# A transformer block on eight cores: the resonance threshold as key rows, stack evictions of the second attention on VectorE, and a new order

## The chip, the cores and the metric

The kernel runs on the 8 cores of one Trainium2 chip, 4 of the 32 sequences on each, and no core waits for another. The metric is device time in microseconds of the slowest core. In a core TensorE (PE; its weight loads are shown apart as PEld) multiplies, VectorE (DVE), ScalarE (ACT) and GpSimd (POOL) work on the results, and SyncE (SP) issues the transfers. TensorE's clock is granted at one of two levels, 1.2 or 2.4 GHz; the profile gives it as a share of the full one.

## The reference

For x of 32 sequences x 256 tokens x 128 channels, and a layer norm ahead of each part:

```python
x = x + 0.5 * L0_ffn(layernorm(x))      # router of 3 layers, top 2 of 8 experts, capacity 40
x = x + L0_attn(layernorm(x))           # 16 heads of 8, 4 key heads, window of 128 each side, softmax
x = x + 0.5 * L0_ffn(layernorm(x))
x = x + 0.5 * L1_ffn(layernorm(x))      # silu(x Wg) * (x Wu) Wd, hidden 384
x = x + L1_attn(layernorm(x))           # the "resonance" attention, below
x = x + 0.5 * L1_ffn(layernorm(x))
```

The second attention has no softmax. Per head of 8 channels, with q and k of unit length:

```python
align = einsum('bhqd,bhkd->bhqk', q, k)
resonance = 0.5 + 0.5 * tanh((align - 0.27) * 15.0)        # = sigmoid(30 * (align - 0.27))
modulation = resonance * gate_q[..., :, None] * gate_k[..., None, :]
fused = einsum('bhqk,bhkd->bhqd', modulation, v)
```

## The kernel before

Each core holds 4 sequences, called streams 0 to 3, wholly in on-chip memory. Every part of the model is a chain of steps per stream (`stats`, `norm`, `norm_t`, `router1`, four `router2`, ... `gate_up`, `down`), and each engine has a function of the step's name for what it does in it. The steps of the four streams are interleaved by `MERGE`, three strings of digits: each digit says which stream takes its next step (4 is the preparing of weights). The three strings are three parts of the program, with the two expert rounds (`experts`, all streams at once) between them. `schedule()` expands them to one list `STEPS`, and every engine runs through this list in order. So an engine that waits in one step holds up all its later steps. `bank_plan` gives each step's results banks of PSUM in the same order; an engine waits for a full bank with `wait_full`, TensorE for a free one with `wait_free`.

`EXTRA` puts filler matmuls (`constants_matmuls`, 128x512 of ones, line 935 before) ahead of chosen steps on TensorE. Their results are overwritten. 99 of them run before: 21 in the first part, 27 in the second, 51 in the third.

The second attention (step names `norm_t2`, `qkv1`, `unit`, `split1`, `stack1_t`, `gate_t`, `resonance`, `project1`): `qkv1` computes q and k; twelve small GpSimd operations (three Newton steps) find the lengths; `unit` scales; ScalarE and VectorE split each number into a high part of reduced precision and the rest, and write them to `qs` and `ks`, where every head has 32 columns: 24 used (high, high, low for q; high, low, high for k; `USED`) and 8 of padding, which GpSimd fills with zeros in `add_bias`. `stack1_t` transposes them with 16 matmuls (L544) into four banks, and four copies bring these to `qT` and `kT`: two on ScalarE (L1149), two on VectorE (L1575). Then come 8 units per stream: scores (four matmuls of 24 rows, L910), one sigmoid of 128x1024 on ScalarE (L1106) with scale 30 and a bias from a small tile, `resonance_bias` = -8.1, and values (four matmuls, L927) two units later. ScalarE needs another function table at the first sigmoid.

The gated layer: per stream three chunks, each a tanh on ScalarE (L1121) and two multiplies on VectorE (L1620, L1626), one after the other; then `down` (L846). The layer norm's inverse square root is a power on GpSimd (L1240). At the start the router weights arrive in pieces, and ScalarE and VectorE (L1420) split them into two halves, for which `router2` of stream 0 waits.

## Time and profile before

| | |
|---|---|
| median of 3 runs | 339.3 us (338.53 to 351.26) |
| profiled execution, own time | 340.51 us |
| its span on the slowest core (core 0) | 338.7 us |
| spans of the eight cores | 334.0 to 338.7 us |
| busy in the span, core 0 | PE 317.1, PEld 250.3, DVE 215.0, ACT 185.9, POOL 97.7 us |
| filler matmuls (L935) | 99 |

The time of an execution is 1.8 us longer than its span. A busy TensorE is not one at full rate: a matmul counts from its start to its modelled end, and several overlap. The spans differ between cores although all run the same program, so the list of cores and the windows of granted clock are to be read beside the busy times.

### The profile page before, as it was taken

What the parts mean: (1) busy time and instruction counts of PE and PEld (TensorE: products, weight loads), DVE (VectorE), ACT (ScalarE), POOL (GpSimd) and SP (SyncE); (2) the same over time, 40 slices, a digit from 0 to 9 for tenths busy, and PEclk for the clock granted to TensorE, in tenths of its full rate; (3) what the DMA queues carried; (4) which work ended last, traced back from release to release, by engine and by line L of the source; (5) the groups of instructions that cost most, each with busy time, mean ns of one, the idle gap of its engine ahead of it and who ended that gap; (6) DMA issues with size and microseconds to landing.
All of it is one profiled execution on the core that took longest, in us unless ns stands there. A gap on an engine that the chain in (4) does not pass through costs nothing.

```text
span 338.7 us, 6870 instructions; the slowest of 8 cores (334.0 to 338.7 us)
## 1 busy us (share of the span) xinstructions
PE 317.1 (94%) x2547; PEld 250.3 (74%) x2547; DVE 215.0 (63%) x625; ACT 185.9 (55%) x392; POOL 97.7 (29%) x225
## 2 busy tenths in 40 slices
PE   5599998998799999999999999999999899999995
PEld 3499996997765454555799978999878486665695
DVE  3747578347888868534666778336877556344685
ACT  2536432335656474888745423262255878889731
POOL 4010016002520232535201135001168753731000
PEclk9879999999999999999999999999999789999999
DMA  7991000000000000000000000000000000000001
GB/s 136 349 309 69 3 0 2 1 2 1 2 0 0 2 3 0 2 0 2 2 1 2 2 0 2 0 2 2 0 2 0 3 0 3 2 1 2 2 15 49
DMA packets 2049, 8.25 MB, mean 24 GB/s; under 512 B 224, under 2 KB 992, under 8 KB 1760
## 3 DMA queue, kind: packets, MB, share of 16 engines
q1 hardware_dynamic: 2016, 7.81, 7.6%
q8 instruction: 21, 0.34, 0.4%
q14 instruction: 12, 0.10, 0.1%
HBM read 7.28 MB, written 0.52 MB: 23 GB/s over the span
## 4 chain that ended last, share of the span: by engine, by line
PE 79%; DVE 11%; ACT 4%; issue 3%; POOL 1%; DVEq 0%; ACTq 0%; POOLq 0%
PE psum L556 7%; PE psum L559 6%; PE psum L557 6%; PE psum L935 6%; PE psum L657 5%; PE psum L669 5%; PE psum L927 5%; PE psum L795 5%; PE psum L741 4%; PE psum L779 4%; PE psum L544 3%; PE psum L910 3%; PE psum L536 3%; DVE big_r L1589 3%; PE psum L696 3%
## 5 line engine op out<-in xcount | busy, mean ns | idle before, releaser
L1240 POOL TENSOR_TENSOR rstd<-var_eps,minus_half 128x2 f32<-128x2 f32 (+1 forms) x24 | 18.2, 762 | 113.7 <-DVE var_eps L1363 113.6
L1589 DVE TENSOR_REDUCE big_r<-psum 128x4 fp32r<-128x1024 f32 x32 | 38.0, 1222 | 11.9 <-PE psum L748 11.7
L935 PE MATMUL psum<-ones_r 128*128 128x512 f32 x99 | 37.3, 455 | 4.9 <-POOL expert_no L1233 3.9
L556 PE MATMUL psum<-big_r,rW_halves 128*128 128x256 f32 x128 | 37.8, 296 | 2.2 <-issue 2.2
L559 PE MATMUL psum<-big_r,rW_halves 128*128 128x256 f32 x128 | 36.8, 288 | 0.0
L557 PE MATMUL psum<-big_r,rW_halves 128*128 128x256 f32 x128 | 36.8, 288 | 0.0
L556 PEld LDWEIGHTS psum<-big_r,rW_halves 128*128 128x128 f32 x128 | 25.2, 197 | 2.8 <-issue 2.8
L557 PEld LDWEIGHTS psum<-big_r,rW_halves 128*128 128x128 f32 x128 | 25.2, 197 | 0.0
L559 PEld LDWEIGHTS psum<-big_r,rW_halves 128*128 128x128 f32 x128 | 25.2, 197 | 0.0
L935 PEld LDWEIGHTS psum<-ones_r 128*128 128x128 f32 x99 | 18.3, 202 | 9.2 <-POOL expert_no L1233 3.9
L1382 DVE TENSOR_SCALAR xn<-x,mean_var,rstd 128x128 f32<-128x128 f32 x48 | 18.6, 486 | 9.9 <-POOL rstd L1240 9.9
L741 PE MATMUL psum<-kT_r,qT_r 128*128 128x512 f32 x64 | 22.9, 440 | 0.4 <-DVE big_r L1589 0.3
L1055 ACT ACTIVATE hid<-psum,w_small 128x160 f32<-128x160 f32 x32 | 10.0, 394 | 22.4 <-PE psum L657 22.4
L657 PE MATMUL psum<-kT,w_expert 128*128 128x160 f32 x128 | 19.5, 300 | 1.2 <-issue 1.2
L1547 DVE SCALAR_TENSOR_TENSOR x<-psum,x 128x256 f32<-128x256 f32 x24 | 10.1, 422 | 14.7 <-PE psum L819 8.7
L657 PEld LDWEIGHTS psum<-kT,w_expert 128*128 128x128 f32 x128 | 18.0, 190 | 1.9 <-issue 1.0
L669 PE MATMUL psum<-hid,w_expert 128*128 128x160 f32 x128 | 19.3, 299 | 0.0
L1021 ACT ACTIVATE hid<-psum,w_small 128x256 f32<-128x256 f32 x16 | 7.6, 474 | 20.7 <-PE psum L559 20.6
L1121 ACT ACTIVATE hid<-psum 128x256 f32<-128x256 f32 x24 | 9.1, 384 | 16.9 <-DVE hid L1620 11.7
L1527 DVE TENSOR_SCALAR hid<-psum,w_small 128x160 f32<-128x160 f32 x32 | 10.1, 376 | 12.6 <-PE psum L657 12.6
L669 PEld LDWEIGHTS psum<-hid,w_expert 128*128 128x128 f32 x128 | 18.0, 190 | 0.0
L544 PE MATMUL psum<-ident_r,big_r 128*128 128x128 f32 x136 | 17.6, 277 | 0.3 <-issue 0.2
(218 smaller groups left out, 832.3 us busy)
## 6 DMA issues: line engine op xcount, KB each, us to landing
w_expert<-w_expert_dram SPq DMA_DIRECT2D x2, 2048.0 KB, 19.9
kT<-w_router_dram SPq DMA_DIRECT2D x2, 512.0 KB, 10.4
qT<-w_quantised_dram SPq DMA_DIRECT2D x1, 576.0 KB, 22.3
w_dense<-w_dense_dram SPq DMA_DIRECT2D x1, 544.0 KB, 22.4
out_dram<-x SPq DMA_DIRECT2D x4, 128.0 KB, 1.7
x<-x_dram SPq DMA_DIRECT2D x1, 384.0 KB, 6.2
kT<-w_router_dram SPq DMA_DIRECT2D x1, 256.0 KB, 3.6
x<-x_dram SPq DMA_DIRECT2D x1, 128.0 KB, 2.7
```

The source lines that it names most:

```text
L544: last = pe.matmul(cols(step, s, n, i, t * P, (t + 1) * P), src(t), ident_r[:, :], start=(t == 0), stop=True, skip_group_check=True)
L556: pe.matmul(o, weights[0], high, start=start, stop=False)
L557: pe.matmul(o, weights[1], high, start=False, stop=False)
L559: return pe.matmul(o, weights[0], low, start=False, stop=stop)
L657: last = pe.matmul(expert_hidden(s, n, i, c), W["eW1"][:, i, c * P:(c + 1) * P], slotT[:, i, :, :].rearrange("p b c -> p (b c)"), start=Tr ...
L669: last = pe.matmul(cols("experts", s, n, e // EG, e % EG * SLOT4, (e % EG + 1) * SLOT4), W["eW2"][:, e, c, :], hh[:, e, c, :], start=(c == ...
L741: pe.matmul(cols("row_max", s, n, 0, g // 2 * PSF, (g // 2 + 1) * PSF), qT[s][:, m, t * P:(t + 1) * P], kT[s][:, g:g + 2, b * SEQ:(b + 1) ...
L795: last = pe.matmul(cols(*sums, jp * SEQ, (jp + 1) * SEQ)[c * PART:(c + 1) * PART, :], vv, pr[:, c, :], start=(u == 0), stop=True, skip_gro ...
L935: pe.matmul(out, ones_r[:, :], ones_r[:, None, :].to_broadcast([P, PSF // P, P]), start=True, stop=True, skip_group_check=True)
L1240: pool.tensor_tensor(rstd[s][:, 0:rows, :], var_eps[s][:, 0:rows, :], minus_half[:, 0:rows, :], ALU.pow) \
L1382: dve.tensor_scalar(dst[s][:, t, :], x[s][:, t, :], mean_var[s][:, t, 0:1], rstd[s][:, row, t:t + 1], ALU.subtract, ALU.mult) \
L1589: dve.tensor_reduce(qs[s][:, t, 4 * m:4 * m + 4, USED:USED + 1], cols("row_max", s, n, 0, 0, 2 * PSF).rearrange("p (g k) -> p g k", g=KV), ...
```

## The change

Three things change. First, the threshold 0.27 leaves the sigmoid's bias and goes into the score matmuls: three of the eight padding columns of `ks` hold minus the parts of 0.27 (three parts, each exact in the reduced precision), the padding of `qs` holds ones, and the score matmuls take 27 rows (`BIASED`) instead of 24. GpSimd fills the paddings with five memsets per stream instead of two. Second, all four copies of `stack1_t` are VectorE's. Third, `MERGE`, `AT_START` and `EXTRA` have new values: 113 fillers, 22 in the first part (three of them at the very start, as soon as the tile of ones is written), 28 in the second, 63 in the third.

```diff
-AT_START = 0
-EXTRA = {("norm_t", 0, 0): 7, ("router1", 0, 0): 1, ("norm_t", 3, 0): 6, ("logits_sum", 2, 0): 1,
+AT_START = 3
+EXTRA = {("router1", 0, 0): 1, ("norm_t", 3, 0): 8, ("router2", 0, 0): 5, ("prefix", 2, 0): 2,
...
+THRESHOLD_PARTS = (0.26953125, 491 / 2 ** 20, THRESHOLD - 0.26953125 - 491 / 2 ** 20)
+BIASED = 3 * HD + len(THRESHOLD_PARTS)
...
-                            rows = slice(r * PART, r * PART + USED)
+                            rows = slice(r * PART, r * PART + BIASED)
...
-                def stack1_t(s, n):
-
-                    copy_stacks("stack1_t", s, n, 0, qT, n)
-                    copy_stacks("stack1_t", s, n, 2, kT, n)
-
...
-                    "resonance": lambda s, n: attend("resonance", s, n, ACT.Sigmoid, 2 * SHARP, resonance_bias[:, 0:1]),
+                    "resonance": lambda s, n: attend("resonance", s, n, ACT.Sigmoid, 2 * SHARP, 0.0),
...
-                    pool.memset(qs[s][:, :, :, USED:PART].bitcast(F32), 0.0).then_inc(pads_set[s], 1)
-                    pool.memset(ks[s][:, :, :, USED:PART].bitcast(F32), 0.0).then_inc(pads_set[s], 1)
+                    pool.memset(qs[s][:, :, :, USED:PART].bitcast(F32), 1.0).then_inc(pads_set[s], 1)
+                    for i, part in enumerate(THRESHOLD_PARTS):
+                        pool.memset(ks[s][:, :, :, USED + i:USED + i + 1].bitcast(F32), -part) \
+                            .then_inc(pads_set[s], 1)
+                    pool.memset(ks[s][:, :, :, BIASED:PART].bitcast(F32), 0.0).then_inc(pads_set[s], 1)
...
-                    copy_stacks("stack1_t", s, n, 1, qT, n)
-                    copy_stacks("stack1_t", s, n, 3, kT, n)
+                    for i in range(4):
+                        copy_stacks("stack1_t", s, n, i, (qT, kT)[i // 2], n)
```

Line numbers of the changed kernel differ by up to three from those before (L935 is L937 there, L910 is L912, L544 is L546).

TensorE at the start, between `router1` of stream 0 and the first `router2`; the fillers are the `ones_r` rows, and the two transposes are stream 3's. Before:

```order
L559 MATMUL psum<-shareT_r,rW_halves 128x256
L935 MATMUL psum<-ones_r 128x512 x6
L536 MATMUL psum<-ident,xn 128x128 x2
L556 MATMUL psum<-big_r,rW_halves 128x256
L557 MATMUL psum<-big_r,rW_halves 128x256
L559 MATMUL psum<-big_r,rW_halves 128x256
```

Now, at the same place on TensorE:

```order
L561 MATMUL psum<-shareT_r,rW_halves 128x256
L937 MATMUL psum<-ones_r 128x512 x8
L538 MATMUL psum<-ident,xn 128x128 x2
L937 MATMUL psum<-ones_r 128x512 x5
L558 MATMUL psum<-big_r,rW_halves 128x256
L559 MATMUL psum<-big_r,rW_halves 128x256
L561 MATMUL psum<-big_r,rW_halves 128x256
```

Two fillers more stand ahead of the transposes and five new ones behind them.

TensorE around the first units of the second attention, those of stream 1: the stack of 16 (`ident_r`), a combine of stream 2 (six `eo,shareT`), the gate transpose, scores (`qT_r,kT_r`) and values (32x256). Before:

```order
L871 MATMUL psum<-w_gates,shareT 128x32 x2
L544 MATMUL psum<-ident_r,big_r 128x128 x16
L696 MATMUL psum<-eo,shareT 128x128 x6
L536 MATMUL psum<-ident,xn 128x128 x2
L910 MATMUL psum<-qT_r,kT_r 128x256 x8
L935 MATMUL psum<-ones_r 128x512 x2
L910 MATMUL psum<-qT_r,kT_r 128x256 x4
L927 MATMUL psum<-probs,w_expert 32x256 x4
```

Now, at the same place on TensorE:

```order
L873 MATMUL psum<-w_gates,shareT 128x32 x2
L937 MATMUL psum<-ones_r 128x512 x4
L546 MATMUL psum<-ident_r,big_r 128x128 x16
L937 MATMUL psum<-ones_r 128x512 x2
L698 MATMUL psum<-eo,shareT 128x128 x6
L538 MATMUL psum<-ident,xn 128x128 x2
L912 MATMUL psum<-qT_r,kT_r 128x256 x4
L937 MATMUL psum<-ones_r 128x512 x2
L912 MATMUL psum<-qT_r,kT_r 128x256 x4
L937 MATMUL psum<-ones_r 128x512
L912 MATMUL psum<-qT_r,kT_r 128x256 x4
L929 MATMUL psum<-probs,w_expert 32x256 x4
```

Four fillers stand ahead of the stack and two ahead of the combine that had none, and three instead of two among the first scores.

TensorE in the last gated layer, with the stream in the tile's number (`big0` is stream 0's input of `down`, `xn2` stream 2's normalised tile). Before, after the last matmuls of stream 3's `gate_up`:

```order
L559 MATMUL psum<-shareT_r,up_halves 128x256
L846 MATMUL psum<-down_f,big0 128x128 x6
L846 MATMUL psum<-down_f,big3 128x128 x6
L536 MATMUL psum<-ident,xn2 128x128 x2
L556 MATMUL psum<-xnT_r1,gate_halves 128x256
L557 MATMUL psum<-xnT_r1,gate_halves 128x256
```

Now, after stream 0's `gate_up` and stream 2's `project1`:

```order
L821 MATMUL psum<-w_dense,shareT 128x128 x2
L937 MATMUL psum<-ones_r 128x512 x6
L538 MATMUL psum<-ident,xn3 128x128 x2
L848 MATMUL psum<-down_f,big0 128x128 x6
L937 MATMUL psum<-ones_r 128x512
L848 MATMUL psum<-down_f,big1 128x128 x6
L538 MATMUL psum<-ident,xn2 128x128 x2
L558 MATMUL psum<-xnT_r3,gate_halves 128x256
```

The gated layers ran for streams 0, 3, 1, 2 and run for streams 1, 0, 3, 2 now, with seven fillers and two `down` steps between the second and the third.

## Rows read from the trace of the kernel before

**Rows 1.** List of cores: span and mean granted TensorE clock of each.

```profile
core 0: 338.7 us, clock 0.979
core 1: 334.0 us, clock 1.000
```

**Rows 2.** Page, part 1: busy us, share of the span, instructions of each engine.

```profile
PE 317.1 (94%) x2547; PEld 250.3 (74%) x2547; DVE 215.0 (63%) x625; ACT 185.9 (55%) x392; POOL 97.7 (29%) x225
```

**Rows 3.** Windows, core 0: length, busy PE, PEld, DVE, ACT, POOL, clock, DMA share, GB/s.

```profile
16.00:20.00 4.00, 4.00 (x21) 4.00 (x21) 3.05 (x17) 0.47 (x1) 1.18 (x2) 0.50 1.01 303
265.00:270.00 5.00, 3.95 (x35) 1.65 (x36) 2.40 (x9) 4.10 (x5) 3.53 (x6) 0.63 0.02 5
300.00:325.00 25.00, 24.99 (x271) 16.57 (x268) 14.39 (x48) 19.84 (x26) 3.73 (x9) 1.00 0.01 1
```

**Rows 4.** Timeline of TensorE at the start, core 0; the last row is core 1's.

```profile
9.58 1.56 PE L935 MATMUL psum<-ones_r 128*128 128x512 f32 x6
12.31 0.59 PE L536 MATMUL psum<-ident,xn 128*128 128x128 f32 x2 [1.17 <-DVE xn L1382]
15.13 0.55 PE L556 MATMUL psum<-big_r,rW_halves 128*128 128x256 f32 x1 [2.24 <-issue]
...
20.39 0.35 PE L556 MATMUL psum<-big_r,rW_halves 128*128 128x256 f32 x1
...
20.70 0.28 PE L559 MATMUL psum<-big_r,rW_halves 128*128 128x256 f32 x1
...
14.29 0.36 PE L556 MATMUL psum<-big_r,rW_halves 128*128 128x256 f32 x1 [0.85 <-issue]
```

**Rows 5.** Timeline of VectorE at the start, core 0: splitting the second router weight.

```profile
13.81 2.51 DVE L1420 TENSOR_TENSOR rW_halves<-kT,rW_halves 128x1024 fp32r<-128x1024 f32 x2 [1.30 <-ACT rW_halves L996]
```

**Rows 6.** Timeline of TensorE: first combine after the second experts, core 0, then core 1.

```profile
228.01 2.92 PE L696 MATMUL psum<-eo,shareT 128*128 128x128 f32 x24
...
225.07 2.92 PE L696 MATMUL psum<-eo,shareT 128*128 128x128 f32 x24
```

**Rows 7.** Groups by line, ScalarE: count, busy us, mean ns of one, idle before and releaser.

```profile
L1106 ACT ACTIVATE hid<-psum,resonance_bias 128x1024 f32<-128x1024 f32 x12 | 13.2, 1112 | 0.5 <-PE psum L910 0.5
L1106 ACT ACTIVATE hid<-psum 128x1024 f32<-128x1024 f32 x12 | 12.3, 1024 | 4.0 <-PE psum L779 4.0
L1149 ACT ACTIVATE qT_r<-psum 128x512 fp32r<-128x512 f32 x20 | 11.2, 596 | 3.4 <-PE psum L544 3.2
```

**Rows 8.** Line 1575, VectorE's stack copies: min/median/max ns, first and last start.

```profile
L1575 DVE CAST qT_r<-psum x4: 682/691/692, 260.9 to 301.1; 128x512 fp32r<-128x512 f32 x4
```

**Rows 9.** Timeline around the first sigmoids, core 0: ScalarE, ScalarE, TensorE.

```profile
263.22 1.28 ACT L1106 ACT_TABLE_LOAD   x1
264.52 1.11 ACT L1106 ACTIVATE probs<-psum,resonance_bias 128x1024 f32<-128x1024 f32 x1
...
265.78 0.64 PE L927 MATMUL psum<-probs,w_expert 128*32 128x256 f32 x8 [1.29 <-ACT probs L1106]
```

**Rows 10.** Waits of the weight loads, 262 to 325 us: total us, times, longest.

```profile
PEld psum L927 <- issue: 1.7, 2, 1.5
PEld psum L927 <- ACT hid L1106: 1.3, 3, 0.8
```

**Rows 11.** Timeline of ScalarE and VectorE in the last gated layer, core 0.

```profile
317.25 0.38 ACT L1121 ACTIVATE hid<-psum 128x256 f32<-128x256 f32 x1 [0.24 <-PE psum L559]
318.25 0.38 ACT L1121 ACTIVATE hid<-psum 128x256 f32<-128x256 f32 x1 [0.62 <-DVE hid L1620]
...
323.06 0.38 ACT L1121 ACTIVATE hid<-psum 128x256 f32<-128x256 f32 x1 [0.93 <-PE psum L559]
...
334.39 0.42 DVE L1626 TENSOR_TENSOR big<-hid,psum 128x256 f32<-128x256 f32 x1
```

**Rows 12.** Line 910, score matmuls (as rows 8), and a narrow memset of GpSimd.

```profile
L910 PE MATMUL psum<-qT_r,kT_r x128: 271/278/577, 262.7 to 319.1; 24*128 24x256 f32 x128
...
84.25 0.12 POOL L1314 MEMSET big_r<- 128x8 f32 x1
```

More of the change, by code:

```diff
@@ new lines @@
+    ("0040303444310013002133213321121103100332020131220021223112322132"),
+    ("402002213021440201230132001300310310030110201011010011033130013313331223211221303213312330210223"
+     "1002103221113022320123021300233121123023120301021133321300233223232213122003122"),
+    ("103110103101011010030311203313310122113211130023110020320010222032003310321311230322133310002322"
+     "322303222312022320123232"),
+)
+AT_START = 3
+EXTRA = {("router1", 0, 0): 1, ("norm_t", 3, 0): 8, ("router2", 0, 0): 5, ("prefix", 2, 0): 2,
+         ("dispatch", 3, 0): 1, ("dispatch", 1, 0): 2, ("experts", 0, 0): 1, ("combine", 0, 0): 3,
+         ("norm_t", 2, 1): 2, ("qkv", 2, 0): 1, ("stack_t", 0, 0): 3, ("norm_t", 1, 1): 2,
+         ("row_max", 0, 1): 2, ("row_max", 0, 4): 2, ("stack_t", 1, 0): 4, ("window", 2, 1): 3,
+         ("norm_t", 0, 2): 1, ("router2", 0, 4): 1, ("prefix", 3, 1): 1, ("logits_sum", 2, 1): 1,
+         ("prefix", 2, 1): 1, ("experts", 0, 1): 3, ("slots", 0, 1): 1, ("combine", 3, 1): 1,
+         ("gate_up", 1, 0): 3, ("down", 0, 0): 4, ("qkv1", 1, 0): 2, ("slots", 2, 1): 2,
+         ("norm_t2", 0, 0): 6, ("norm_t", 3, 3): 3, ("gate_up", 3, 0): 4, ("down", 3, 0): 1,
+         ("split1", 1, 0): 1, ("stack1_t", 1, 0): 4, ("combine", 2, 1): 2, ("resonance", 1, 1): 2,
+         ("resonance", 1, 2): 1, ("split1", 0, 0): 2, ("norm_t", 2, 3): 4, ("resonance", 0, 1): 4,
+         ("resonance", 0, 3): 2, ("resonance", 2, 0): 1, ("project1", 1, 0): 1, ("resonance", 3, 7): 1,
+         ("norm_t", 3, 4): 6, ("gate_up", 1, 1): 1, ("down", 1, 1): 1}
@@ L264, in macaron_kernel @@
         minus_half = sb("minus_half", [P, 2, NT])
-        resonance_bias = sb("resonance_bias", [P, 1])
+        warm_in = sb("warm_in", [P, 1])
         warm_up = sb("warm_up", [P, 1])
@@ L884, in stack1_t @@
                 def stack1_t(s, n):
-                    pe.wait_ge(pads_set[s], 9)
+                    pe.wait_ge(pads_set[s], 12)
                     pe.wait_ge(q_stacked[s], n + 1)
@@ L1183, in _ @@
                     "qkv": qkv, "stack_t": stack_t,
-                    "gate_up": gate_up, "qkv1": qkv1, "unit": unit, "split1": split1, "stack1_t": stack1_t,
+                    "gate_up": gate_up, "qkv1": qkv1, "unit": unit, "split1": split1,
                     "router1": router1,
@@ L1187, in _ @@
                     "window": lambda s, n: attend("window", s, n, ACT.Exp, HD ** -0.5, 0.0),
-                    "resonance": lambda s, n: attend("resonance", s, n, ACT.Sigmoid, 2 * SHARP, resonance_bias[:, 0:1]),
+                    "resonance": lambda s, n: attend("resonance", s, n, ACT.Sigmoid, 2 * SHARP, 0.0),
                 }
                 act.wait_ge(consts_done, 2)
-                act.activation(warm_up[:, :], resonance_bias[:, :], ACT.Tanh)
+                act.activation(warm_up[:, :], warm_in[:, :], ACT.Tanh)
                 for step, s, n in STEPS:
@@ L1212, in _ @@
                 const(pool.memset(ones_r[:, :].bitcast(F32), 1.0))
-                const(pool.memset(resonance_bias[:, :], -2 * SHARP * THRESHOLD))
+                const(pool.memset(warm_in[:, :], 0.0))
                 const(pool.memset(ones_b[:, :], 1.0))
@@ L1668, in split1 @@
                     dve.wait_ge(gates_known[s], 1)
-                    dve.wait_ge(pads_set[s], 10)
+                    dve.wait_ge(pads_set[s], 13)
                     wait_full(dve, "split1", s, n, 0)
```

18 lines of the change are left out of this document (removed).

## The prediction

> **What bounds the kernel now.** I read the page first: TensorE is busy for 94% of the span, no other engine for two thirds [rows 2]. So the question is where TensorE waits, and where it is slow. The list of cores comes next: core 0 sets the time with 338.7 us at a mean granted clock of 0.979, core 1 ends at 334.0 us at 1.000 with the same instructions [rows 1]. The 4.7 us between them are the cheapest time in this kernel. The windows say where they lie: core 0 has 0.50 (1.2 of 2.4 GHz) from 16 to 20 us and 0.63 from 265 to 270 us [rows 3], where core 1, with a mean of 1.000, has neither.
>
> The first slow stretch is seen instruction by instruction. After six filler matmuls TensorE idles 1.17 us for the normalised tile of stream 3, does two transposes, and idles 2.24 us until the halves of rW2 exist [rows 4]. Then 24 matmuls of 256 columns take from 15.13 to 20.39, or 0.219 us each. At the full clock a filler of 512 columns took 0.22 us (six in 1.56 us, where one alone is about 0.46 long), so 256 columns need about 0.12 us [rows 4]. The second follows the first sigmoids: ScalarE loads a table for 1.28 us, starts the first sigmoid at 264.52, and TensorE resumes at 265.78 after 1.29 us idle [rows 9]. What that stretch costs: from the first combine matmul of the second expert round to the end, core 0 needs 338.7 - 228.01 = 110.7 us, core 1 334.0 - 225.07 = 108.9 us, a difference of 1.8 us [rows 1, 6].
>
> In the second attention (about 262 to 321 us) TensorE's weight loads waited 1.7 us with no releaser shown (1.5 of it the wait for the table and first sigmoid), and 1.3 us for later sigmoids of L1106 [rows 10]. That is 3.0 us, and about bounds what a faster ScalarE can give back in this stage. In the last 20 us the chain tanh, multiply, multiply of the gated layer (L1121, L1620, L1626) sets the pace: a chunk takes 1.0 us (317.25 to 318.25), a stream three chunks, and the four streams run from 317.25 to 334.8 us, with a hole before stream 3's first tanh at 323.06 [rows 11].
>
> **The change part by part.** The sum is made against the profiled execution, 340.51 us for a span of 338.7 us; the median of the runs is 339.3, 1.2 us less.
>
> *Threshold as three key rows.* The score matmuls contract over 27 rows instead of 24. With 24 rows and 256 columns the median is 278 ns, and 128 rows with 256 columns take 0.28 us [rows 4, 12]; rows cost nothing, so 0. The sigmoid loses its bias operand: with it 1112 ns, the exponential without it 1024 ns on the same 128x1024 tile [rows 7]. I put the 88 ns to the operand, not the function: 32 x 0.088 = 2.8 us less on ScalarE. GpSimd gets three more memsets per stream and one becomes smaller; the nearest row, a narrow memset, is 0.12 us [rows 12], so at most 0.36 us per stream, behind them on that queue the next inverse square root and the twelve Newton steps. I take 0; the bounds are 0 and +0.4 us, for the one stream that everything waits for.
>
> *Four evictions on VectorE.* ScalarE loses eight of 596 ns, 4.8 us [rows 7]; VectorE gains eight of 691 ns, 5.5 us [rows 8]. VectorE is at 63% and keeps room, but the four of a stream now run one behind the other where two pairs ran side by side. The last of them lands about one eviction later, 0.6 to 0.7 us, before the stream's first score matmul can go, and the statistics and the add of the next stream are queued behind it. Stream 1 has no other attention to hide it; the new order puts a combine of six matmuls and two fillers there. The other three streams are covered by units of their neighbours. Taken: +0.3 us (0 to +2.6, which is 4 x 0.65).
>
> *What ScalarE's 7.6 us buy.* They count only where TensorE waits for it: the 3.0 us above. The table load stays where it is (behind the gate copy, before the first sigmoid), so of that wait 0.1 us goes; of the rest about all, since each such wait follows sigmoids 0.09 shorter and an eviction less. Some waits shorter than the view lists go with them. Taken: -1.5 us (0 to -3.0).
>
> *The start.* Seven fillers that waited for all constants (until 3.94 us) become three that wait for the first; eight instead of six stand before the transpose of stream 3, and five new ones before router2 of stream 0. Each costs 0.22 us; two more shorten the idle 1.17 to about 0.7, five more (1.1 us) the idle 2.24 to about 1.1 us. They lie wholly in waits: the start of router2 is set by VectorE's two halves of rW2, that end at 13.81 + 2.51 = 16.3 us [rows 5], and no filler moves that. Core 1, which waited 0.85 us there, kept its clock [rows 4]; with 1.1 us I expect all cores to. Gain: 24 x (0.219 - 0.12) = 2.4 us, less about 0.4 us that TensorE would then wait for the second half: -2.0 us on the slowest core, 0 on core 1.
>
> *The rest of the order.* Fillers rise from 99 to 113, in the last of the three parts from 51 to 63. At 0.22 to 0.24 us each, the 14 cost 3.4 us if none of them meets a wait. Five are the start's. Of the others, seven stand in the tail (six before stream 3's last norm transpose, one between two down projections), where the tanh chain sets the pace. That chain now runs streams 1 and 0 without a hole and then 3 and 2; each stream takes 3.0 us (three chunks of 1.0), so the 17.6 us could be 16. Taken: -1.0 us (-2 to +0.7, the fillers if exposed, half hidden). The remaining ones in the attention stand in a stage like that from 300 to 325 us, where TensorE is busy for 24.99 of 25 us [rows 3]; half exposed: 6 x 0.24 / 2 = +0.7 us (0 to +1.4). The first two parts keep their count within two; the moves there I leave at 0, plus or minus 1 us.
>
> *The second low stretch.* Three fillers instead of two stand before the first values now, but the 1.28 us table load and the first sigmoid still lie between. TensorE still idles for about 1 us there. With eight cores I expect one of them to fall again, so this stays in the time: 0 (down to -1.8).
>
> Sum: 340.5 + 0.3 - 1.5 - 2.0 - 1.0 + 0.7 = 337.0 us for a profiled execution, 337.0 - 1.2 = **335.8 us** for the median; I say 336.
>
> **The rivals.**
> *A: both low stretches go and ScalarE's relief is whole.* For it: core 1 already holds the clock through both stages, and more filler stands in front of the sigmoids (four and two around stream 1's stacks). Against: the table load is untouched. It gives 340.5 - 2.0 - 1.8 - 3.0 - 1.0 = 332.7, or 331.5 us for the median. Chance 0.2.
>
> *B: TensorE was the bound already, and the change does nothing.* ScalarE's 7.6 us are off the path, fillers and the tail cancel, and the low stretch at 16 us moves to another place instead of going. Taking only the evictions and half of the start's gain: 340.5 + 0.3 - 1.0 = 339.8, median 338.6. For it: the 24.99 of 25 us [rows 3]. Against: the 3.0 us of seen waits. Chance 0.27.
>
> *C: VectorE becomes the one that is waited for.* One mechanism, the second attention's stacks: four evictions of 0.69 us in a row hold back each stream's first scores by 0.65 us, and the statistics, norms and gate multiplies of other streams behind them by up to 4 x 0.69 = 2.8 us per stream; the fillers placed for the planner's times then no longer fall into waits. It decides against the change once the delay passes the 1.5 us of the relief. 340.5 + 2.6 + 3.4 - 2.0 = 344.5, median 343.3; with the low stretch at the start still there 345.3. The Trainium skill, TensorEngine Tiling (Array Packing), section PSUM Bottleneck, speaks for this one: it says to use both ScalarE and VectorE to empty PSUM, and the change takes one of them off. Against it: from 300 to 325 us VectorE is busy for 14.4 us and ScalarE for 19.8 us [rows 3], so that VectorE has the room. Chance 0.08.
>
> **How the numbers follow.** Forecast 0.45, A 0.20, B 0.27, C 0.08. The likeliest is the forecast: 336. The range leaves out C and the low end of A: 331 to 341. Its own bounds come from the terms: all costs high is 340.5 + 0.4 + 2.6 + 1.4 + 0.7 + 1 - 2.0 = 344.6 us of profile, all gains whole 340.5 - 3.0 - 2.0 - 2.0 - 1.8 - 1 = 330.7, and neither end is likely as a whole. A measurement of this kernel can tell about 2% from no change, so the lines are 332.5 and 346.1 us. Faster by over 2%: most of A and the low edge of the forecast, 0.23. Slower by over 2%: a third of C, and a low stretch in a new place, 0.03. Within 2%: 0.74.
>
> **What would show it.** Sigmoids of 128x1024 at about 1024 ns and score matmuls at an unchanged 278 ns show the first part; eight more VectorE casts at 691 ns and eight fewer ScalarE copies the second. Right at the start: router2 beginning near 15 us after less than 2 us of idle time, and granted clock 1.00 from 16 to 20 us on every core. Right in the attention: TensorE's waits for L1106's successor under 1 us in total, and ScalarE's busy time down by 7.6 us to about 178 us. Right in the tail: four tanh chains within 16 us. I am wrong if the list of cores still shows a low stretch before 25 us, if TensorE's idle time before score matmuls names VectorE's casts, or if the time from the second combine to the end on a core with clock 1.00 is longer than 108.9 us.

## The result and the profile after

The changed kernel takes 337.96 us (median of 16 runs, 336.46 to 372.12). Against the kernel before, run beside it on the same chip, the ratio is 0.9957 with a 95% interval of 0.9939 to 0.9975: 0.4% faster, where 1.0% was forecast. In some runs (those over 350 us) the cores of one half of the chip, or of both, had a lower granted clock than in the rest; ratios and comparisons here are of the others.

The profiled execution took 337.76 us, its slowest core 336.0. First the list of cores, then part 1 of the page (as [rows 1, 2]).

```profile
core 0: 335.2 us, clock 0.993
core 1: 336.0 us, clock 0.993
core 2: 335.6 us, clock 0.994
...
core 5: 334.2 us, clock 1.000
```

```profile
PE 317.9 (95%) x2561; PEld 250.2 (74%) x2561; DVE 218.6 (65%) x633; ACT 179.1 (53%) x384; POOL 98.2 (29%) x237
```

ScalarE is down from 185.9 to 179.1 us, VectorE up by 3.6: the work has moved as planned. Now the windows of core 1, two of them those of [rows 3], the other one new:

```profile
16.00:20.00 4.00, 4.00 (x37) 4.00 (x36) 2.80 (x12) 2.17 (x6) 0.69 (x1) 1.00 0.99 340
88.50:92.50 4.00, 3.40 (x11) 2.08 (x11) 1.23 (x1) 2.84 (x8) 2.04 (x8) 0.58 0.00 0
265.00:270.00 5.00, 4.43 (x39) 3.09 (x39) 3.54 (x7) 4.32 (x8) 3.83 (x9) 1.00 0.02 5
```

The two low stretches of before are gone on all eight cores, and a third one has come, at 88.5 to 92.5 us on cores 0 to 2 (0.58 here). It follows three waits, as the timeline of TensorE on core 1 shows (start, duration, idle time before in brackets; core 5, which kept the clock, has the same three):

```profile
78.93 1.58 PE L698 MATMUL psum<-eo,shareT 128*128 128x128 f32 x12 [0.52 <-ACT eo L1068]
...
81.91 0.41 PE L538 MATMUL psum<-ident,xn 128*128 128x128 f32 x2 [0.72 <-DVE xn L1382]
...
89.10 1.13 PE L743 MATMUL psum<-kT_r,qT_r 128*128 128x512 f32 x2 [1.03 <-issue]
```

The start on core 1, as [rows 4]: thirteen fillers fill the waits, and router2 begins at 14.37 at full rate.

```profile
9.23 2.68 PE L937 MATMUL psum<-ones_r 128*128 128x512 f32 x8
12.44 0.59 PE L538 MATMUL psum<-ident,xn 128*128 128x128 f32 x2 [0.53 <-DVE xn L1382]
12.78 1.41 PE L937 MATMUL psum<-ones_r 128*128 128x512 f32 x5
14.37 0.36 PE L558 MATMUL psum<-big_r,rW_halves 128*128 128x256 f32 x1 [0.18 <-issue]
```

The instructions themselves (as [rows 7, 8, 12]): sigmoid and exponential in one group (the 32 sigmoids alone are 1.03 us each in the trace of core 1), the casts of the stack, the score matmuls.

```profile
L1108 ACT ACTIVATE hid<-psum 128x1024 f32<-128x1024 f32 x24 | 24.6, 1028 | 3.2 <-PE psum L781 2.4 <-PE psum L912 0.6
```

```profile
L1575 DVE CAST qT_r<-psum x8: 680/682/692, 259.7 to 300.9; 128x512 fp32r<-128x512 f32 x8
```

```profile
L912 PE MATMUL psum<-qT_r,kT_r x128: 271/277/384, 262.5 to 313.2; 27*128 27x256 f32 x128
```

### The profile page after: what moved, and what is told of

Same layout as the page of the kernel before. It is cut to its first block, busy times and chain, and to the rows that moved or that the text cites. A ratio compares the mean times of both kernels' runs of the same rounds, so it can differ in the third digit from the quotient of the medians.

```text
span 336.0 us, 6912 instructions; the slowest of 8 cores (332.3 to 336.0 us)
## 1 busy us (share of the span) xinstructions
PE 317.9 (95%) x2561; PEld 250.2 (74%) x2561; DVE 218.6 (65%) x633; ACT 179.1 (53%) x384; POOL 98.2 (29%) x237
## 4 chain that ended last, share of the span: by engine, by line
PE 75%; DVE 14%; ACT 3%; DMA 3%; issue 2%; POOL 1%; SPq 0%; DVEq 0%; ACTq 0%
PE psum L558 7%; PE psum L561 6%; PE psum L559 6%; PE psum L671 5%; PE psum L937 5%; PE psum L797 5%; PE psum L929 5%; PE psum L743 4%; PE psum L659 4%; PE psum L781 4%; DVE big_r L1589 3%; PE psum L546 3%; PE psum L912 3%; PE psum L538 3%; DMA kT<-w_router_dram 3%; PE psum L848 3%
## 5 line engine op out<-in xcount | busy, mean ns | idle before, releaser
L1237 POOL TENSOR_TENSOR rstd<-var_eps,minus_half 128x2 f32<-128x2 f32 (+1 forms) x24 | 18.1, 759 | 113.8 <-DVE var_eps L1363 113.5
L937 PE MATMUL psum<-ones_r 128*128 128x512 f32 x113 | 39.9, 449 | 1.1 <-POOL warm_in L1210 1.1
L558 PE MATMUL psum<-big_r,rW_halves 128*128 128x256 f32 x128 | 37.1, 290 | 0.4 <-DVE rW_halves L1420 0.2
L559 PE MATMUL psum<-big_r,rW_halves 128*128 128x256 f32 x128 | 35.8, 279 | 0.0
L561 PE MATMUL psum<-big_r,rW_halves 128*128 128x256 f32 x128 | 35.7, 279 | 0.0
L1108 ACT ACTIVATE hid<-psum 128x1024 f32<-128x1024 f32 x24 | 24.6, 1028 | 3.2 <-PE psum L781 2.4
L743 PE MATMUL psum<-kT_r,qT_r 128*128 128x512 f32 x64 | 23.6, 453 | 1.6 <-issue 1.0
L558 PEld LDWEIGHTS psum<-big_r,rW_halves 128*128 128x128 f32 x128 | 24.1, 188 | 1.4 <-issue 1.0
L937 PEld LDWEIGHTS psum<-ones_r 128*128 128x128 f32 x113 | 20.8, 205 | 5.2 <-issue 1.1
L559 PEld LDWEIGHTS psum<-big_r,rW_halves 128*128 128x128 f32 x128 | 24.1, 188 | 0.0
L561 PEld LDWEIGHTS psum<-big_r,rW_halves 128*128 128x128 f32 x128 | 24.0, 188 | 0.0
L1108 ACT ACTIVATE probs<-psum 128x1024 f32<-128x1024 f32 x18 | 18.4, 1027 | 5.1 <-PE psum L781 4.0
L659 PE MATMUL psum<-kT,w_expert 128*128 128x160 f32 x128 | 19.5, 300 | 0.9 <-ACT kT L1038 0.9
L1108 ACT ACTIVATE big<-psum 128x1024 f32<-128x1024 f32 x16 | 16.5, 1030 | 6.4 <-PE psum L781 6.0
L659 PEld LDWEIGHTS psum<-kT,w_expert 128*128 128x128 f32 x128 | 18.0, 190 | 1.6 <-issue 1.6
L1527 DVE TENSOR_SCALAR hid<-psum,w_small 128x160 f32<-128x160 f32 x32 | 10.0, 375 | 13.1 <-PE psum L659 13.1
## 6 DMA issues: line engine op xcount, KB each, us to landing
qT<-w_quantised_dram SPq DMA_DIRECT2D x1, 576.0 KB, 21.4
w_dense<-w_dense_dram SPq DMA_DIRECT2D x1, 544.0 KB, 21.7
```

Source lines behind the costliest of these rows:

```text
L558: pe.matmul(o, weights[0], high, start=start, stop=False)
L559: pe.matmul(o, weights[1], high, start=False, stop=False)
L561: return pe.matmul(o, weights[0], low, start=False, stop=stop)
L659: last = pe.matmul(expert_hidden(s, n, i, c), W["eW1"][:, i, c * P:(c + 1) * P], slotT[:, i, :, :].rearrange("p b c -> p (b c)"), start=Tr ...
L743: pe.matmul(cols("row_max", s, n, 0, g // 2 * PSF, (g // 2 + 1) * PSF), qT[s][:, m, t * P:(t + 1) * P], kT[s][:, g:g + 2, b * SEQ:(b + 1) ...
L937: pe.matmul(out, ones_r[:, :], ones_r[:, None, :].to_broadcast([P, PSF // P, P]), start=True, stop=True, skip_group_check=True)
```

## Where the time went, stage by stage

The starts of certain matmuls on TensorE (first expert matmul L657, first combine L696, first row maximum L741, second experts and combine, first stack transpose L544 after it, first scores L910, last values L927, last `down` L846; L659, L698, ... after) cut the span into stages. On cores that keep the clock most of them repeat within 0.15 us from core to core and run to run. Three don't: the first differs by up to 2.4 us (the wait for the input's transfer alone by 1.7), the stage from the second combine to the first stack is 0.7 to 1.0 us shorter on some cores, and first scores to last values spreads by 0.25 us in the new order. So outside the first stage effects of 0.2 to 0.3 us show that the time of a run can't tell. Cores here: 1 and 0 before, 5 (which keeps the clock) and 1 after, and one core each of four experiments that come below, which keeps the clock in the stages shown.

| stage, us | before, core 1 | before, core 0 | after, core 5 | after, core 1 | keys, core 0 | evictions, core 5 | both, old order, core 1 | order alone, core 2 |
|---|---|---|---|---|---|---|---|---|
| to the first expert matmul | 53.5 | 56.6 | 53.5 | 53.4 | | | | |
| to the first combine | 21.7 | 21.7 | 21.4 | 21.4 | 21.7 | 21.8 | 21.7 | 21.4 |
| to the first row maximum | 15.2 | 15.2 | 14.3 | 14.3 | 15.2 | 15.4 | 15.3 | 14.2 |
| first attention and routing | 112.9 | 112.9 | 113.8 | 115.4 | 112.9 | 112.9 | 112.9 | 113.9 |
| second experts | 21.7 | 21.7 | 22.9 | 22.9 | 21.7 | 21.7 | 21.7 | 22.9 |
| second combine to first stack | 31.2 | 31.1 | 31.1 | 31.1 | 31.3 | 31.2 | 31.3 | 31.0 |
| first stack to first scores | 3.51 | 3.51 | 4.08 | 4.08 | 3.54 | 4.63 | 4.73 | 3.89 |
| first scores to last values | 56.5 | 58.3 | 54.5 | 54.7 | 56.0 | 55.6 | 55.0 | 55.2 |
| last values to last `down` | 14.35 | 14.34 | 15.26 | 15.26 | 14.34 | 14.34 | 14.34 | 15.25 |

Columns of cores that keep the clock add up to nearly the same before and after (330.6 and 330.7 us): what the second attention gives (2.0) and the way to the row maximum (1.3), the others take back (0.9, 1.2, 0.6 and 0.9). The slowest core gains 2.7, from 338.7 to 336.0: 3.1 at the start and 3.6 in the second attention, since it had both low stretches, and it pays 2.5 in the first attention, 1.6 of them for the new one.

The runs say the same with more cores. In the comparison of the first four experiments, 51 of 280 cores of the kernel before (35 runs) had a mean granted clock of 0.997 or more, and the median span of those was 334.1 us. After, it was 65 of 112 cores (14 runs), with a median of 334.0. **A core that keeps its clock needs as long as before; more cores keep it.** The time is that of the slowest of eight, so it gains only as much as the unluckiest core does.

## The experiments

**The parts alone.** Four kernels on one chip: key rows with before's evictions and order; the four casts on VectorE alone; both with before's order; the new `MERGE`, `AT_START` and `EXTRA` alone.

```diff
keys_only:       + the key rows, sigmoid bias 0.0      (MERGE, EXTRA, stack1_t as before)
evict_only:      + stack1_t: range(4) on VectorE       (the rest as before)
both_old_order:  + both
order_alone:     + MERGE, AT_START, EXTRA              (the rest as before)
```

> Before's order and evictions, only the threshold as key rows and the sigmoid without its bias operand. Theory 1 (TensorE waits for ScalarE only in a few places): the 32 sigmoids get 0.09 us shorter each, 2.8 us in all, of which the path takes the share that is waited for: -0.2 to -0.8 us. Theory 2 (ScalarE is off the path but for the first sigmoid): within 0.2 us of before. Both: sigmoids near 1024 ns, score matmuls at 278 ns, low stretches of the clock unchanged.

> Before's order and threshold, only the four stack copies of the second attention on VectorE. Theory 1 (prediction): stream 1's first scores land 0.6 to 0.7 us later, the other streams are covered, and ScalarE's 4.8 us buy up to 1 us: -0.7 to +0.4 us. Theory 2 (VectorE waited for at every stream): +1 to +2.6 us, and TensorE's waits for VectorE's casts appear at the stacks' scores.

> Both changes of the second attention with before's order and fillers. Theory 1: between -1.2 and 0 us against before, less than the whole change. Theory 2 (the two changes only pay with the order that was made for them): +0.3 to +2 us. The low stretches at the start and at the first sigmoids should stay in both.

> The new order and fillers, with before's bias operand and two stack copies on ScalarE. Theory 1 (the order carries the start's gain and pays for it elsewhere): the low stretch before 25 us is gone, the second experts' segment is 1.2 us longer as in the whole change, and the time is between that of before and that of the whole change (-0.5 to 0 us of before). Theory 2 (the order is only right with the relieved ScalarE): slower than before by 0.5 us or more, with waits for sigmoids in the second attention.

Ratios to before, with intervals: keys 0.9999 (0.9983 to 1.0015), evictions 1.0003 (0.9989 to 1.0018), both 0.9990 (0.9975 to 1.0004), order 1.0005 (0.9990 to 1.0021). None is told from no change. The stages are clearer. The key rows take 0.55 us out of the second attention and the evictions 0.95; together 1.5, from 56.5 to 55.0. The evictions also cost 1.1 us ahead of the first scores, where TensorE now waits for the last cast (core 0 of both with the old order; the same 1.15 on core 1):

```profile
262.23 0.73 PE L914 MATMUL psum<-qT_r,kT_r 27*128 27x256 f32 x8 [1.15 <-DVE kT_r L1577]
```

So with before's order the two changes are worth 0.2 us in all (1.5 less 1.2, and 0.1 ahead of the stack). In the new order they are worth 0.3: against the order alone, the whole change takes 0.6 less in the second attention (54.5 against 55.2), and 0.2 and 0.1 more in the two stages ahead of it. The other growths of the whole change, 0.9, 1.2 and 0.9 us, are all in the column of the order alone: they are the order's. The order alone lost the low stretch at the start on all eight cores of its profile, and had one between 263 and 271 us on six (core 0, 0.79), after these waits for the first sigmoids:

```profile
262.00:270.00 8.00, 7.06 (x46) 5.39 (x44) 5.03 (x12) 6.38 (x13) 5.27 (x12) 0.79 0.01 3
```

```profile
262.73 0.64 PE L925 MATMUL psum<-probs,w_expert 128*32 128x256 f32 x8 [0.67 <-ACT probs L1104]
263.64 0.64 PE L925 MATMUL psum<-hid,w_expert 128*32 128x256 f32 x8 [0.27 <-ACT hid L1104]
```

In the whole change the same waits are 0.39 and 0.18, and no core of its profile fell there (before: 1.29 and 0.27, five of eight fell; both with the old order: 1.15 ahead of the first scores and 0.18 at the second values, four of eight fell):

```profile
265.39 0.64 PE L929 MATMUL psum<-probs,w_expert 128*32 128x256 f32 x8 [0.39 <-ACT probs L1108]
266.21 0.64 PE L929 MATMUL psum<-hid,w_expert 128*32 128x256 f32 x8 [0.18 <-ACT hid L1108]
```

**The fillers at the start, and the whole once more.**

```diff
-AT_START = 3
-EXTRA = {("router1", 0, 0): 1, ("norm_t", 3, 0): 8, ("router2", 0, 0): 5,
+AT_START = 0
+EXTRA = {("norm_t", 0, 0): 7, ("router1", 0, 0): 1, ("norm_t", 3, 0): 6,
```

> The changed kernel with the start's fillers as before: none at once, seven for stream 0's norm transpose, six ahead of stream 3's, none ahead of the second router. Theory 1 (the fillers keep the clock at the start): the low stretch at 14 to 20 us is back on four or more cores, and the time rises by 1 to 2 us. Theory 2 (the moved steps of the order do it, not the fillers): the clock holds on all cores and the time is that of the changed kernel.

> The changed kernel once more, beside the next three on one chip. Theory 1 (the order alone and the two changes alone gave nothing measurable, and only together shorten the first waits for sigmoids so far that the second low stretch of the clock goes): 0.4% below before again, no low stretch near the first sigmoids on any core. Theory 2 (the difference to the parts was only between chips): within 0.15% of before. The low stretch at 88 to 93 us should be seen on some cores again.

old_start: 0.9990 of before (0.9962 to 1.0018), and seven of eight cores had the low stretch at 14 to 20 us again. Cores that keep the clock in it: 14 of 64. The fillers keep the clock at the start, not the moved steps. The whole change gave too few runs here for a ratio; in its profile one core had the stretch at 89 us and two others the one after the first sigmoids. That one is rarer than in the order alone, not gone.

**The new low stretch.**

```diff
-         ("norm_t", 2, 1): 2,
+         ("norm_t", 2, 1): 5, ("row_max", 0, 0): 4,
```

> The changed kernel with seven more fillers between the first experts' combine and the first row maxima: three more ahead of stream 2's norm transpose (where TensorE idles 0.72 us) and four ahead of the first row maximum (1.03 us). Theory 1 (the new low stretch at 88 to 93 us comes from these waits and is what holds the slowest cores back): it goes on all cores, the fillers add at most 0.3 us, and the time falls by 0.8 to 1.6 us against the changed kernel. Theory 2 (the low stretch moves to yet another place, as rival B had it): one shows up elsewhere and the time stays within 0.5 us of the changed kernel's.

> The kernel with seven more fillers at 80 to 89 us once more, for its time. Theory 1: no low stretch at 88 to 93 us on any core, the stretches of the core without one unchanged, and 1 to 1.6 us below the changed kernel (336.4 to 337.0 us if that is 338.0). Theory 2 (it moves elsewhere): one shows up at another place, and the time is within 0.5 us of the changed kernel's.

The first gave too few runs for a ratio. In both profiles no core fell at 89 us, and the seven fillers cost nothing: 14.26 us to the row maximum and 113.8 for the next stage as without them. Core 1 of the second:

```profile
80.64 1.40 PE L937 MATMUL psum<-ones_r 128*128 128x512 f32 x5
...
88.07 1.14 PE L937 MATMUL psum<-ones_r 128*128 128x512 f32 x4
89.27 0.70 PE L743 MATMUL psum<-kT_r,qT_r 128*128 128x512 f32 x2
```

Cores that keep the clock: 66 of 80. Yet the ratio is only 0.9947 (0.9921 to 0.9973), since the slowest core sets the time, and in its profile one of eight still fell at 264 us.

**The second experts.** The stage's 1.2 us are a wait. VectorE's product L1495 takes 0.18 us, but 1.07 while GpSimd runs its product L1260; after the change three such steps stand in a row ahead of the first eviction L1527, which starts 3.3 us behind the first expert matmul (204.53) instead of 1.8 (205.25 - 203.41 on core 1 before, where two stood there). The rows are VectorE's, GpSimd's and TensorE's, core 1 after:

```profile
203.35 0.18 DVE L1495 TENSOR_TENSOR small<-small 128x16 f32<-128x16 f32 x1
...
206.85 1.07 DVE L1495 TENSOR_TENSOR small<-small 128x16 f32<-128x16 f32 x1
207.84 2.42 DVE L1527 TENSOR_SCALAR hid<-psum,w_small 128x160 f32<-128x160 f32 x8
...
206.62 1.26 POOL L1260 TENSOR_TENSOR probs<-hid_r,small 128x640 f32<-128x640 f32 x1
...
209.23 1.32 PE L671 MATMUL psum<-hid,w_expert 128*128 128x160 f32 x8 [1.20 <-DVE hid L1527]
```

The Trainium skill, GPSIMD Engine Reference, section Specifications, says that GpSimd shares its access to SBUF with VectorE and contends with VectorE instructions that have two SBUF inputs; L1495 has two, and 1.07 against 0.18 agrees. So does the reciprocal L1493, with one input: started at 206.65, in the same GpSimd product, it took 0.17 us.

```diff
 the last steps ahead of the second experts, one digit moved:
-dispatch 1, prefix 2, weigh 2, dispatch 0, share_of 0, share_of 3, share_of 1
+dispatch 1, share_of 1, prefix 2, weigh 2, dispatch 0, share_of 0, share_of 3
```

> The changed kernel with one step moved: share_of of stream 1, ahead of the second experts, goes back to where it stood before (right behind its dispatch). Theory 1 (three share_of steps in a row, each holding VectorE's small product L1495 for 1.07 instead of 0.18 us while GpSimd's product L1260 runs, make the first eviction L1527 late, and TensorE waits 1.20 us for it): that wait falls to 0.3 us or less, the stretch from the first expert matmul to the first combine goes from 22.86 to about 21.7 us, and 0.8 to 1.2 us of the whole. Theory 2 (the three fillers ahead of the experts and the moved slots step make the 1.2 us): it stays above 22.5 us.

The wait fell to 0.15 us and the stage to 21.81, as theory 1 had it. But the ratio is 1.0011 (0.9986 to 1.0035): the stage ahead grew by 1.3 us on cores that keep the clock (115.1 against 113.8), because now the last slot products are late, and those new waits let the clock fall at 204 us on four cores of its profile (core 0, first TensorE, then VectorE):

```profile
202.54 0.41 PE L632 MATMUL psum<-hid_r 128*128 128x320 f32 x1 [1.04 <-DVE hid_r L1507]
...
204.81 5.17 PE L659 MATMUL psum<-kT,w_expert 128*128 128x160 f32 x24 [0.72 <-ACT kT L1038]
...
202.41 1.24 DVE L1483 TENSOR_TENSOR small<-small,top 128x16 f32<-128x16 f32 x1
```

The wait was moved, not removed. Another product of VectorE with two inputs, L1483, now falls into GpSimd's (1.24 us; 0.17 in the changed kernel); ScalarE's next instruction waits for it, and behind that stands the copy L1038 for which TensorE waits 0.72 us. Together with the seven fillers:

> The seven fillers at 80 to 89 us and the moved share_of step together. If both theories hold and add up: no low stretch before 250 us, 1.0 us less ahead of the second combine, and 335.4 to 336.2 us, 1.0 to 1.2% below before. If either of them fell, within 0.4% of the changed kernel.

0.9986 (0.9965 to 1.0007), higher than with the fillers alone (0.9947), though the two intervals just overlap. On cores that keep the clock the moved step costs 0.2 us (115.1 and 21.8 against 113.8 and 22.9); the rest of the difference was not explained.

**The tail.** After the change ScalarE's chains have a hole, from 320.64 to 325.51 us (core 1):

```profile
320.26 0.38 ACT L1123 ACTIVATE hid<-psum 128x256 f32<-128x256 f32 x1 [0.62 <-DVE hid L1620]
322.03 0.38 ACT L973 ACTIVATE xnT_r<-psum 128x256 fp32r<-128x256 f32 x1 [1.38 <-PE psum L538]
325.16 0.38 ACT L973 ACTIVATE xnT_r<-psum 128x256 fp32r<-128x256 f32 x1 [2.75 <-PE psum L538]
325.51 0.39 ACT L1123 ACTIVATE hid<-psum 128x256 f32<-128x256 f32 x1
```

Before, they had two, 3.4 us ahead of 318.35 and 2.4 us ahead of 323.60 (core 1):

```profile
318.35 0.39 ACT L1121 ACTIVATE hid<-psum 128x256 f32<-128x256 f32 x1 [0.93 <-PE psum L559]
```

After the change stream 2's residual add waits behind stream 0's multiplies on VectorE (321.54 after 321.20), and stream 3's gated layer behind stream 2's transposes on TensorE:

```profile
321.20 0.42 DVE L1626 TENSOR_TENSOR big<-hid,psum 128x256 f32<-128x256 f32 x1
321.54 0.42 DVE L1547 SCALAR_TENSOR_TENSOR x<-psum,x 128x256 f32<-128x256 f32 x1
```

Two experiments, one on the order (with four fillers in the tail instead of seven), one on the fillers alone:

```diff
 new_tail:
-gate_up 1, resonance 2, gate_up 0, project1 2, stats 2, norm_t 3, norm 2, down 0, down 1, norm_t 2, gate_up 3
+gate_up 1, resonance 2, norm_t 3, project1 2, stats 2, gate_up 0, norm 2, gate_up 3, norm_t 2, down 1, down 0
-         ("norm_t", 3, 4): 6, ("gate_up", 1, 1): 1, ("down", 1, 1): 1}
+         ("project1", 2, 0): 1, ("gate_up", 1, 1): 1, ("gate_up", 3, 1): 3}
 no_tail_fill:
-         ("norm_t", 3, 4): 6, ("gate_up", 1, 1): 1, ("down", 1, 1): 1}
+         ("gate_up", 1, 1): 1}
```

> The changed kernel with its last steps in another order: project1 and statistics of stream 2 ahead of stream 0's gated layer, stream 3's ahead of stream 2's norm transpose, and four fillers instead of seven. Theory 1 (the hole of 4.9 us in ScalarE's tanh chains, 320.64 to 325.51, comes from stream 2's residual add queued behind stream 0's multiplies and from stream 3's gated layer queued behind stream 2's transposes): from the last values to the last down matmul 13.3 to 14.3 us instead of 15.26, and 1 to 2 us less in all. Theory 2 (the seven fillers and the chain's own length set the tail): the tail stays over 15 us.

> The changed kernel without the seven fillers in the last gated layers (six ahead of stream 3's norm transpose, one between two down projections). Theory 1 (the steps' order sets the tail, the fillers lie in its hole): last values to last down matmul stays at 15.26 us, within 0.2, on cores that keep the clock. Theory 2 (the fillers are exposed): the tail falls to 13.7 to 14.6 us. If the clock falls in the tail instead, it gets longer.

The new order of the tail missed: 15.44 us instead of 15.26. The hole is gone from its middle, but `project1` now stands ahead of stream 0's `gate_up` and waits for the eviction of the last values, and two `down` stand ahead of the last `gate_up` (core 4):

```profile
317.18 0.71 PE L821 MATMUL psum<-w_dense,shareT 128*128 128x128 f32 x4 [0.67 <-DVE shareT L1598]
...
323.51 2.94 PE L848 MATMUL psum<-down_f,big 128*128 128x128 f32 x24
326.21 0.36 PE L558 MATMUL psum<-xnT_r,gate_halves 128*128 128x256 f32 x1
```

(Its ratio was 0.9929, 0.9904 to 0.9955, from 4 runs in which 28 of 32 cores kept the clock; the stages give the order no part in that.) Without the fillers the tail is 14.91: they cost 0.35 us where seven outside a wait would cost 1.6, and the rest of the tail's 0.9 us is the order's. The clock held in the tail without them; 0.9933 (0.9920 to 0.9946).

**Fillers alone.** What was left open was whether the gain needs the change at all. The kernel before got the fillers of the start, and five more ahead of the first values; nothing else. The other three are the new order alone with three more fillers there, both changes with before's order and fillers in their waits, and the changed kernel with the three repairs that cost nothing.

```diff
 before_fill:
-AT_START = 0
-EXTRA = {("norm_t", 0, 0): 7, ("router1", 0, 0): 1, ("norm_t", 3, 0): 6,
+AT_START = 3
+EXTRA = {("router1", 0, 0): 1, ("norm_t", 3, 0): 8, ("router2", 0, 0): 5,
-         ("resonance", 1, 2): 2,
+         ("resonance", 1, 2): 7,
 order_fill (on order_alone):
+         ("resonance", 1, 2): 4,
 both_fill (on both_old_order, with the start as above):
+         ("resonance", 1, 0): 5, ("resonance", 1, 2): 3,
 best (on the changed kernel):
+         ("norm_t", 2, 1): 5, ("row_max", 0, 0): 4, ("resonance", 1, 2): 3,
-         ("norm_t", 3, 4): 6, ("down", 1, 1): 1
```

> The kernel before with fillers alone changed: three at once instead of seven for stream 0's norm transpose, eight instead of six ahead of stream 3's, five new ones ahead of router2 of stream 0, and five more ahead of the third score group of the first unit, before the first values (a wait of 1.29 us). Theory 1 (the whole gain of the change is clock that is kept, and fillers alone keep it): both low stretches gone on most cores, and 0.4 to 0.9% below before without key rows, evictions or a new order. Theory 2 (the shorter sigmoid and the relieved ScalarE are needed): the low stretch at the first sigmoids stays on three or more cores, and less than 0.3% is gained.

> The new order with before's bias operand and evictions, and three fillers more before the first values. Theory 1 (that kernel lost its gain to the low stretch near 264 us because TensorE waited 0.67 us there, where the whole change waits 0.40): the wait falls under 0.2 us, the low stretch there shows on at most two cores instead of six, and the time is 0.2 to 0.6% below before, like the whole change. Theory 2 (something else lets the clock fall there): still on four or more cores and within 0.15% of before.

> Key rows and evictions of the change with before's order, the fillers of the start as in the change, five fillers ahead of the first scores (where TensorE waits 1.15 us for VectorE's casts) and one more before the first values. Theory 1 (as for the fillers alone): clock kept on most cores, cores that keep it at 333.5 to 334 us, 0.6 to 1.1% below before. Theory 2 (the new order is needed): less than 0.3%.

> The changed kernel with the seven fillers at 80 to 89 us, without the seven of the tail, and with two more before the first values (a wait of 0.40 us). If the three effects add: no low stretch at 89 us, one core in ten or fewer with one near 263 us, tail 14.91 us, and 335.0 to 336.3 us, 0.9 to 1.2% below before. If the stretch near 263 us doesn't depend on that wait, as often as in the changed kernel with the seven fillers at 80 to 89 us (one core in eight), and 336.5 us or more.

| kernel | median, us | ratio to before (95%) | cores with a clock of 0.997 or more | median span of those |
|---|---|---|---|---|
| before, in this comparison | | 1 | 22 of 80 | 334.1 |
| before_fill | 336.21 | 0.9908 (0.9885 to 0.9932) | 48 of 48 | 334.0 |
| order_fill | 336.98 | 0.9926 (0.9901 to 0.9951) | 40 of 48 | 334.2 |
| both_fill | 336.23 | 0.9907 (0.9884 to 0.9930) | 48 of 48 | 333.8 |
| best | 335.85 | 0.9897 (0.9871 to 0.9922) | 40 of 40 | 333.5 |

Eight fillers more in the kernel before gain twice what the whole change gained, with every one of 48 cores at a mean clock of 0.997 or more. Core 0 of its profile, two windows, and the first values after the fillers ([rows 9] had a wait of 1.29 us there):

```profile
14.00:20.00 6.00, 5.54 (x45) 5.37 (x46) 4.61 (x19) 1.31 (x4) 1.37 (x2) 1.00 1.01 322
262.00:270.00 8.00, 7.12 (x61) 4.10 (x59) 3.48 (x12) 7.84 (x15) 5.84 (x13) 1.00 0.01 3
```

```profile
260.50 1.85 PE L935 MATMUL psum<-ones_r 128*128 128x512 f32 x7
262.28 0.50 PE L910 MATMUL psum<-qT_r,kT_r 24*128 24x256 f32 x4
262.93 0.64 PE L927 MATMUL psum<-probs,w_expert 128*32 128x256 f32 x8
```

The five fillers cost no time: from the first scores to the last values 56.50 us, as on core 1 before (56.52). In order_fill three fillers took the wait of 0.67 away, and no core of its profile fell there (two fell at 89 us, as the new order does). In best no core fell anywhere; of it 0.35 us are the tail's fillers, the rest is clock. Its lead over before_fill, 0.4 us, is within the intervals.

## Why the prediction was wrong

The forecast was 336 us or -1.0%, measured were 338.0 and -0.4%: inside the range, with the sum wrong. It had two stages, and both are to be checked: from the profiled execution to a profiled execution it said 340.5 to 337.0, and 337.76 was measured; from there to the median it took off 1.2 us. By its own steps:

- **From the profiled execution to the median (-1.2 us).** Wrong: the profiled execution after lies 0.2 below its median, not 1.2 above. This step counted the low clock twice. Of the 35 runs of the kernel before in the first comparison, the three over 340.3 us had a core with a mean clock of 0.979, as the profiled one had, and none of the others had one below 0.982. The 1.2 us by which that execution lay above the median were thus most likely clock too, and the terms below, taken from its slowest core, had already removed it.

- **The start (-2.0 us on the slowest core, 0 on core 1).** Right in cause, too small in size: the stretch is gone on every core, and old_start shows that the fillers do it. The slowest core reaches the first expert matmul 3.1 us earlier; 2.4 less 0.4 had counted only the 24 slow matmuls that the rows showed. On cores that had kept their clock no effect shows against the spread of this stage (53.2 to 53.9 before, 52.2 to 53.6 after).
- **"The low stretch moves to another place"** stood in rival B and was right: it came at 89 us. I had put it at 0.27 together with a change that does nothing, and had no term for it in the sum. It costs 1.6 us on each core that has it. I looked for low stretches where they were, not for waits of 0.5 to 1 us where the clock could fall next.
- **The second low stretch (0, expected to stay).** Wrong. The table load stays, but the wait behind it went from 1.29 to 0.39 us, and no core of the profile fell, up to -1.8. That it hangs on this wait is shown: in order_alone the wait is 0.67 us and six cores fell, order_fill fills it and none fell. Later profiles of kernels with the same waits had it on none to two cores, so its going on all eight was in part luck.
- **ScalarE's relief (-1.5).** Right in size in the old order only: 1.5, of it 0.55 from the key rows and 0.95 from the evictions. In the new order, for which it was forecast, it is 0.6 (order_alone against the whole change), less than half: the order had already taken most of the waits away.
- **The serial evictions (+0.3, "one eviction later").** Wrong in its count: VectorE did two before and does four now, so the last lands two later, 1.1 us where nothing covers it. In the new order the combine and fillers cover nearly all: of the 0.57 us by which the stage grew, 0.38 are already in order_alone (3.89), and the evictions add 0.2.
- **The tail (-1.0).** Wrong sign: +0.9 from last values to last `down`. I had taken the chains' length (17.6 us) and assumed that four streams close up to 16. They take 16.9 (315.13 to 332.01, core 1): the holes of 3.4 and 2.4 us became one of 4.9. But the first chain starts 2.1 us ahead of the last values, where it started 3.7 ahead before, so the end comes 0.9 later against them. By the trace, what sets the tail is the path of stream 2 from its last values through add, statistics, norm and transposes to its own gated layer, with other streams' multiplies ahead of it on VectorE; the one experiment that moved these steps, new_tail, missed, so this is argued and not shown. Shown is that the fillers are 0.35 us of the 0.9, and that order_alone has the whole 0.9.
- **The first two parts (0, plus or minus 1 us).** +0.8 net: -0.3 and -0.95 up to the row maximum, +0.9 in the first attention, +1.2 in the second experts. The last is VectorE and GpSimd in each other's way, which the order shows only to someone who knows that L1495 stalls. Where the 0.9 of the first attention comes from was not looked into; it is in order_alone too.
- **Fillers in the attention (+0.7) and memsets (0).** Wrong sign: the order with its fillers, without the two other changes, takes 1.3 us off the second attention (55.2 against 56.5). What the fillers cost in it and what the moved steps gave were not told apart, nor were the memsets. (The sum took six fillers; the third part has five more outside the tail.)

Rival C, VectorE waited for at every stream, did not happen: in the profile after, no wait of TensorE from 255 to 325 us names a cast. The rule it cited from the Trainium skill (TensorEngine Tiling (Array Packing), section PSUM Bottleneck: use both ScalarE and VectorE to empty PSUM) was right in place and small in size: 1.1 us at the one stack that nothing covers in the old order.

The failed steps, by size: the tail, +0.9 instead of -1.0; the new low stretch, +1.6 where the sum had nothing; the step to the median, +0.2 instead of -1.2; and the first two parts, +0.8 instead of 0. Gains that the sum had missed or made too small gave most of it back: the second low stretch (1.8), the start (1.1) and the second attention (2.0 instead of 0.8). That the result lies inside the range is thus errors that cancel, not a sum that was right.

## What to carry to other kernels

Before anything is moved, split the gain that is hoped for into work on the path and clock that is lost; if the cores that keep the clock are no faster, the change buys only clock, and fillers in the waits buy it more cheaply. Count, over all runs, the cores that keep their clock: with eight cores the slowest sets the time, so a stretch that one core in eight has is still paid in full. Do not subtract from a forecast what the profiled execution lies above the median, before it is clear that the terms have not removed it already. And compare stages between fixed matmuls on cores with the same clock: they resolve 0.2 to 0.3 us where the time of a run resolves 1 us.

## What the runs showed of the hardware

- TensorE's clock fell behind waits that are short one by one: behind 0.67 and 0.27 us it fell on six cores of eight, behind 0.39 and 0.18 on none of eight in that profile and on none to two in those of the kernels made from it, and with fillers in place of the first wait on none (before_fill, order_fill). With the same waits it falls on some cores and not on others.
- A wait's length alone doesn't decide: before, TensorE waited 1.18 and 0.93 us at 82 to 90 us and kept the clock on all eight cores, after it waits 0.72 and 1.03 there and three fell. What differs was not settled.
- A product of 128x16 on VectorE took 0.18 us alone and 1.07 us while GpSimd ran one of 128x640 (1.26 us); a reciprocal of 128x2 took 0.17 us in the same time.
- With the bias as a constant 0 instead of a tile, the sigmoid of 128x1024 takes about 1030 ns instead of 1112; score matmuls of 27 rows take 277 ns, those of 24 took 278.
